# Waiting instructions dropped, the attention layer's maxima split over steps, and one sigmoid per group in the gated layer

**Trace summary.** The page is one execution under the profiler, slowest core; times in us unless marked ns, Lnnn a source line. Parts: engine busy times, 40 slices in busy tenths (PEclk is TensorE's granted clock), DMA queues, the critical chain, the costliest instruction groups (busy, mean ns, idle before and its releaser), DMA issues. The chain is left out here.

```text
span 5976.5 us, 65859 instructions
## 1 busy us (share of the span) xinstructions
PE 3147.5 (53%) x15785; PEld 2580.1 (43%) x15785; DVE 3115.5 (52%) x8346; ACT 1482.0 (25%) x2846; POOL 3389.3 (57%) x3531
## 2 busy tenths in 40 slices
PE   6434444434454444444445777777778535443433
PEld 4333434334344333333333666666666434433332
DVE  6556655555587555544444555555555435433334
ACT  2222222222212000001112444444444311111112
POOL 2555655656521666666663555555555466666664
PEclk8666766667766555556667888889888755555556
DMA  3555665666641111112224555555555411111111
GB/s 88 143 159 162 171 177 164 173 170 171 176 114 39 45 46 47 46 51 57 58 57 81 139 140 139 139 141 142 140 138 144 83 48 49 50 50 49 50 49 39
DMA packets 533638, 615.94 MB, mean 103 GB/s; under 512 B 95885, under 2 KB 418126, under 8 KB 533264
## 3 DMA queue, kind: packets, MB, share of 16 engines
q0 software_dynamic: 141168, 347.22, 22.1%
q1 hardware_dynamic: 392096, 264.52, 16.8%
HBM read 527.32 MB, written 84.05 MB: 102 GB/s over the span
## 5 line engine op out<-in xcount | busy, mean ns | idle before, releaser
L813 POOL DMA_INDIRECT G<-tab,SRC x2640 | 2550.6, 966 | 1896.9 <-issue 756.6
L1583 DVE TENSOR_TENSOR ACCR<-ACCR,PSA 128x128 f32 (+2 forms) x3488 | 1112.8, 319 | 1333.0 <-remote 843.7
L1042 PE MATMUL PSA<-G,S 128*128 128x128 f32 x3326 | 762.1, 394 | 598.1 <-issue 394.8
L877 POOL DMA_INDIRECT G<-tab,MV x783 | 739.9, 945 | 379.2 <-issue 224.0
L1042 PEld LDWEIGHTS PSA<-G,S 128*128 128x128 f32 x3326 | 660.7, 291 | 670.0 <-issue 656.0
L1042 PE MATMUL PSA<-FLG,S 128*128 128x256 f32 x1760 | 527.0, 452 | 271.8 <-DVE FLG L2172 263.8
L1042 PEld LDWEIGHTS PSA<-FLG,S 128*128 128x128 f32 x1760 | 383.1, 224 | 482.1 <-DVE FLG L2172 362.4
L1183 PE MATMUL PB<-QTR,ST 128*128 x1792 | 341.8, 351 | 353.3 <-issue 148.4
L1183 PEld LDWEIGHTS PB<-QTR,ST 128*128 128x128 f32 x1792 | 301.1, 254 | 387.9 <-issue 386.7
L1566 DVE TENSOR_TENSOR S<-PB,REL 128x512 f32<-128x512 f32 x664 | 454.8, 685 | 5.8
L2172 DVE TENSOR_TENSOR FLG<-G,PB 128x512 f32<-128x512 f32 x220 | 150.3, 683 | 466.0 <-ACT PB L1408 416.3
(11 more groups left out here) (416 smaller groups left out, 4346.0 us busy)
## 6 DMA issues: line engine op xcount, KB each, us to landing
mvd<-G SPq DMA_DIRECT2D x224, 256.0 KB
MV<-mvd SPq DMA_DIRECT2D x224, 256.0 KB
SCR<-in_ea_t SPq DMA_DIRECT2D x880, 64.0 KB
G<-tab,SRC POOLq DMA_INDIRECT x2640
S<-relt SPq DMA_DIRECT2D x224, 128.0 KB
SCR<-reld SPq DMA_DIRECT2D x220, 128.0 KB
G<-tab,MV POOLq DMA_INDIRECT x783
tab<-SCR SPq DMA_DIRECT2D x57, 128.0 KB
```

The source lines that it names most:

```text
L813: nc.gpsimd.indirect_dma_start(out=rows[:, slot, j, :], out_offset=None, in_=table, in_offset=bass.IndirectOffsetOnAxis(ap=SRC[:, k:k + 1] ...
L877: nc.gpsimd.indirect_dma_start(out=whole_rows(q, j), out_offset=None, in_=tab1, in_offset=bass.IndirectOffsetOnAxis(ap=SRCALL[:, k:k + 1], ...
L1042: last = nc.tensor.matmul((PSA if banks is None else banks)[:, par, j, 0:width], S[:, slot, j, :], rhs(j), start=True, stop=True)
L1583: v_.tensor_tensor(rows, rows, banks[:, par, j, 0:width], ALU.add).then_inc(s["rows_added"], 1)
```

**Old kernel.**

| what | value |
|---|---|
| time, median of 3 runs | 6022.19 us (6019.68 to 6031.85) |
| the profiled execution's own time | 5978.27 us |
| its span | 5976.5 us |
| instructions in the profile | 65859 |
| TensorE matmuls, busy | 3147.5 us (53%) |
| VectorE, busy | 3115.5 us (52%) |
| ScalarE, busy | 1482.0 us (25%) |
| GpSimd, busy | 3389.3 us (57%) |
| granted TensorE clock, mean | 0.695 |

**Task.**

```python
# first layer (attention, 8 heads), h = relu(layernorm(x))
a    = (k[src] @ rel_att * q[dst]).sum(-1) * rel_pri * inv_sqrt_d   # per edge and head
m    = v[src] @ rel_msg
ae   = exp(a - segment_max(a, dst)[dst])
h_agg = segment_sum(m * (ae / segment_sum(ae, dst)[dst]), dst)
...
# third layer (gated), h = relu(layernorm(x))
gates = sigmoid(h[src] @ W_src + h[dst] @ W_dst + edge_attr @ W_edge)
out   = segment_sum(h[src] @ W_msg * gates, dst) / max(segment_sum(gates, dst), 1e-6)
x     = x + out + h @ W_root + b_root + h
```

**Modification.**

`maxima` becomes five pieces (k = 0, 2 and 4 do VectorE work, k = 1 and 3 are TensorE's `ends` and `carries`), called from five successive steps of the loop, the last being the one before the hook; `exponentials` stays at the hook. VectorE's order within a step changes: the reduction of the scores moves ahead of the last row add, the weighting of the messages behind it. `film` and `breaks` move one iteration earlier. In the gated layer the second sigmoid is gone and the product reads the gates from RHS; the squared distances are written in place. All over the kernel waits that another wait already implies are left out.

```diff
         LAG = sz.part_iters + 1
         hooks = [m * sz.part_iters + LAG for m in range(PARTS)]
+
+        PART_STEPS = sz.part_iters * UNROLL
+        PIECES_FROM = LAG * UNROLL - 5
+
+        def piece(i, u):
+
+            m, k = divmod(i * UNROLL + u - PIECES_FROM, PART_STEPS)
+            return (m, k) if 0 <= m < PARTS and k < 5 else (None, None)
...
@@ -742,7 +750,6 @@
         SRCPM = FLG[:, HC:2 * HC].bitcast(I32)
         SRCTMP = FLG[:, 2 * HC:3 * HC].bitcast(I32)
         RELROW = SCR[:, 0:512].bitcast(BF16).rearrange("p (r e) -> p r e", r=2)
-        FAR = SCR[:, 512:1024]
         EA = SCR[:, 1024:3072].rearrange("p (r j e) -> p r j e", r=RING, j=QUAD)
...
             def step(i, u):
                 q, slot, turn, v = at(i, u, 0)
                 if live(q):
-                    wait(sp, gated["pre_done"], q - RING + 1)
-                    wait(sp, gated["far_known"], q - 1)
+                    wait(sp, gated["st_made"], q - 1)
                     sp.dma_start(RELROW[:, v % 2, :], reld.rearrange("(q r) e -> q (r e)", r=QUAD)[bass.ds(q, 1), :]
                                  .to_broadcast([P, QUAD * P])).then_inc(rel_loaded[v % 2], 16)
...
-        def pe_agg(pe, n, q, slot, par, rhs, width, banks=None, depth=2):
+        def pe_agg(pe, n, q, slot, par, rhs, width, banks=None):
             s = ps[n]
-            pe.wait_ge(s["onehot_ready"], q + 1)
-            wait(pe, s["rows_added"], (q + 1 - depth) * QUAD)
             for j in range(QUAD):
                 last = nc.tensor.matmul((PSA if banks is None else banks)[:, par, j, 0:width], S[:, slot, j, :], rhs(j), start=True, stop=True)
             last.then_inc(s["agg_done"], 1)
@@ -1070,12 +1075,13 @@
...
                                                 QT[:, bass.ds(where, 1), :].rearrange("p o d -> p (o d)"), start=k == 0, stop=k == 1)
@@ -1128,7 +1134,9 @@
                     last.then_inc(reckoned, 1)
                 _, deep, round_, _ = at(i, u, 0, DEEP)
                 pe.wait_ge(s["gathered"][deep], (round_ + 1) * 64)
-                pe_agg(pe, 2, q, slot, slot, lambda j: G1[:, deep, j, :], D, PSQ, BEHIND + 1)
+                if not hist:
+                    pe.wait_ge(s["onehot_ready"], q + 1)
+                pe_agg(pe, 2, q, slot, slot, lambda j: G1[:, deep, j, :], D, PSQ)
...
         @block.tensor
@@ -1166,20 +1174,29 @@
                     last = nc.tensor.matmul(dst, lhs, rhs, start=True, stop=True)
                 last.then_inc(hop_out, 1)
+            def ends(m):
+                pe.wait_ge(s["grp_copied"], (m + 1) * sz.chunk)
+                wait(pe, w["grp_copied"], m * sz.chunk - 1)
+                hop((FMAX[:, sz.span - 1:sz.span], ident[:, :], ENDS[:, 0:P]), (FMAX2[:, 0:1], ident[:, :], ENDS[:, P:2 * P]))
+
             def carries(m):
-                pe.wait_ge(s["grp_copied"], min((m + 1) * sz.chunk + 1, sz.groups))
                 wait(pe, w["grp_copied"], m * sz.chunk)
-                hop((FMAX[:, sz.span - 1:sz.span], ident[:, :], ENDS[:, 0:P]), (FMAX2[:, 0:1], ident[:, :], ENDS[:, P:2 * P]))
                 hop((CLINE(2), small[0:1, 3:4], CARRIES[:, 0:1]), (CLINE(3), small[0:1, 3:4], CARRIES[:, 1:2]))
-                pe.wait_ge(exp_in, m + 1)
             def step(i, u, scores, messages):
+                m, k = piece(i, u)
+                if k == 1:
+                    ends(m)
+                if k == 3:
+                    carries(m)
                 q, slot, turn, v = at(i, u, -1)
                 if scores and valid(q):
-                    pe.wait_ge(s["st_made"], q + 1)
                     wait(pe, s["multiplied"], q - 1)
                     blocks = registers(pe, BROW, q, NB)
+                    pe.wait_ge(s["st_made"], q + 1)
                     for j in range(QUAD):
+                        if j == 1:
+                            pe.wait_ge(ps[0]["gathered"][slot], gathered_by(q, slot, turn))
                         last = nc.tensor.matmul(QD[v % 2][:, j, :], ST[:, v % 2, j, :],
...
                         wait(pe, s["grp_copied"], sz.groups)
+                    if i in hooks and u == 0:
+                        pe.wait_ge(carries_read, hooks.index(i) + 1)
                     nc.tensor.transpose(AEP, ATS[:, (v // 4) % 2, :], ident[:, :]).then_inc(w["grp_turned"], 1)
...
                     hop((CLINE(5), CLINE(4)[:, 24:24 + HEADS], HOP[:, 0:HEADS]))
-                if isinstance(i, int) and i == LAG - 1 and u == UNROLL - 1:
+                if isinstance(i, int) and i == LAG - 2 and u == UNROLL - 1:
                     for n in range(2):
                         hop(*((BRKC[:, n * PARTS + k:n * PARTS + k + 1], ident[:, :], BREAKS[:, k * P:(k + 1) * P]) for k in range(PARTS)))
-            layer0_steps(pe, step, carries)
+            layer0_steps(pe, step)
...
                     blocks = registers(pe, BROW, q, NB)
                     pe.wait_ge(ea_loaded[slot], (turn + 1) * 64)
-                    wait(pe, s["gate_done"], 2 * (q - 1))
                     for j in range(QUAD):
                         nc.tensor.matmul(QD[v % 2][:, j, :], EA[:, slot, j, :], W[:, 4 * D:5 * D], start=j == 0, stop=False,
...
             def spread_rows(q, turn, v):
                 act.wait_ge(rel_loaded[v % 2], (turn + 1) * 16)
-                nc.scalar.activation(FAR, RELROW[:, v % 2, :], ACT.Square, bias=minus_p).then_inc(s["far_known"], 1)
-                wait(act, s["pre_done"], q - 1)
+                far = RELROW[:, v % 2, :]
+                nc.scalar.activation(far, far, ACT.Square, bias=minus_p).then_inc(s["far_known"], 1)
                 act.wait_ge(s["far_known"], q + 1)
-                nc.scalar.activation(ST[:, v % 2, :, :].rearrange("p j e -> p (j e)"), FAR, ACT.Relu, bias=1.0, scale=-1.0
+                nc.scalar.activation(ST[:, v % 2, :, :].rearrange("p j e -> p (j e)"), far, ACT.Relu, bias=1.0, scale=-1.0
                                      ).then_inc(s["st_made"], 1)
             def step(i, u):
                 q, slot, turn, v = at(i, u, -1)
                 if live(q):
                     act.wait_ge(s["pre_done"], q + 1)
-                    wait(act, ps[3]["agg_done"], q - 1)
                     nc.scalar.activation(RHS[:, v % 2, :, D:2 * D], QD[v % 2], ACT.Sigmoid).then_inc(s["gate_done"], 1)
-                    wait(act, s["multiplied"], q)
-                    nc.scalar.activation(GATEP, QD[v % 2], ACT.Sigmoid).then_inc(s["gate_done"], 1)
                 q, slot, turn, v = at(i, u, 1)
                 if live(q):
-                    wait(act, s["st_made"], q)
                     spread_rows(q, at(i, u, 1, 2)[2], v)
...
             def onehot(n, q, slot):
-                if n == 1:
-                    wait(dve, ps[1]["agg_done"], q - 1)
-                else:
-                    wait(dve, ps[n]["agg_done"], q - RING + 1)
                 rel = RELALL if n == 4 else REL
                 return v_.tensor_tensor(S[:, slot, :, :], bc(IOTAP, [P, QUAD, P], 1),
                                         rel[:, bass.ds(q * QUAD, QUAD)].unsqueeze(2).to_broadcast([P, QUAD, P]),
@@ -1573,13 +1586,15 @@
                 s = ps[n]
                 if not (on and (0 <= q < WLIVE if n == 4 else (valid if n == 1 else live)(q))):
                     return lambda j: None
+                wait(dve, s["rows_added"], q * QUAD)
                 blocks = registers(dve, BROWW if n == 4 else BROW, q, NB)
                 def add(j):
                     rows = acc[:, bass.ds(blocks[j], 1), :].rearrange("p o d -> p (o d)")
                     if j == 0:
                         dve.wait_ge(s["agg_done"], q + 1)
-                    wait(dve, s["rows_added"], q * QUAD + j)
+                    else:
+                        dve.wait_ge(s["rows_added"], q * QUAD + j)
                     v_.tensor_tensor(rows, rows, banks[:, par, j, 0:width], ALU.add).then_inc(s["rows_added"], 1)
...
-            def maxima(m):
-
-
-                dve.wait_ge(s["grp_copied"], (m + 1) * sz.chunk)
-                wait(dve, exp_out, m)
+            def maxima(m, k):
...
+                if k == 0:
+                    dve.wait_ge(s["grp_copied"], (m + 1) * sz.chunk)
+                    wait(dve, exp_out, m)
+                    c(v_.tensor_tensor_scan(FMAX, ahead, at_m, 2 * NEG, ALU.add, ALU.max))
+                    c(v_.tensor_tensor_scan(FMAX2[:, ::-1], behind[:, ::-1], at_m[:, ::-1], 2 * NEG, ALU.add, ALU.max))
+                    dve.sem_inc(hop_in, 1)
+                    hops[0] += 1
+                if k == 2:
+                    wait(dve, w["grp_copied"], m * sz.chunk)
+                    dve.wait_ge(hop_out, hops[0])
+                    c(v_.tensor_copy(TOP.rearrange("o k (h t) -> o k h t", h=HEADS)[:, :, :, 1:GROUP + 1],
+                                     ENDS.rearrange("o (k t h) -> o k h t", k=2, h=HEADS)))
+                    c(v_.tensor_copy(lines(top[0])[:, :, 0:1], carry))
+                    c(v_.tensor_tensor_scan(run[0], BRK[:, m, 0, :], top[0], 4 * NEG, ALU.add, ALU.max))
```

(113 more changed lines are left out.)

**Predicted.** The prediction saw no engine kept full, two stages paced by hand-overs and the others by gather issue. It summed 6022 - 125 (maxima) - 45 (second sigmoid) - 15 (fewer instructions) = 5837 us, range 5730 to 5960.

**Outcome.** Run time went down by 2.6%.

The changed kernel takes 5863.79 us (median of 4 runs, 5859.65 to 5873.31) against 6020.93 us for the kernel before (4 runs, the three told of ahead and one more, 6018.37 to 6031.85): ratio 0.9738, 95% interval 0.972 to 0.9755, so 157 us or 2.6% faster. The forecast was 5837 us, range 5730 to 5960.

What follows compares the result with a forecast made beforehand.

Steps and rivals of the forecast that it cites:

- the split of the attention layer's maxima: Attention layer: cutting the maxima into five pieces hides the round trips; half of TensorE's 250 us wait, 125 us off.
- The factor of one half: Attention layer: share of TensorE's about 250 us of hand-over waits, for 13 or so parts, counted as saved: 125 us.
- The second sigmoid: Gated layer: dropping it hands the gates over 0.59 us earlier in 80 waits; 47 us, scaled up 58, counted as 45.
- The waits left out: Whole kernel: the dropped waits were already met in order, so they cost only their dispatch.
- thinner pauses of all engines: Whole kernel: if all-engine pauses are instruction fetches, fewer instructions thin them; 15 us off.
- other stages hardly move: Stages other than the attention and gated layers: paced by gather issue, so they hardly move; no time counted.
- The way to a slower time: Attention layer: scans inside VectorE's steps delay product and row adds, TensorE's new waits add bubbles; about 6,060 us, slower 0.06.
- 20 steps of 1 us: Attention layer, slower case: 20 steps each 1 us longer per part than is hidden would give about 6,060 us.

**Why the prediction was right, with each of its terms off in size.**

**The main cause is the split of the attention layer's maxima.** Putting the block back and leaving all else as changed costs 96 us of the 157. The forecast named it first and counted 125 us: half of the 250 us that TensorE waited for VectorE at the block's two hand-overs. The mechanism was right; that term was too large by 29 us. The factor of one half was a guess. With the maxima left out altogether the kernel took 5852.19 us beside 5863.79, so the whole block had about 108 us on the path (5959.91 - 5852.19; about 100 by the ratios to the kernel before, which was run beside each). The rest of the waits was covered by other work. Part of that cover is seen in the timeline of the kernel before: the gathers run ahead, and GpSimd goes on through the first third of a block (it issues until 558.9 us of a block that runs from 555.7 to 566.4). In all 14 blocks together, 180 us, GpSimd stood 131 us, and it stands 40% of the layer even in the changed kernel. The wait of an engine inside the chain is an upper bound of the gain. GpSimd feeds the layer; its total wait for the product fell from 372.9 to 303.8 us, by 69 us, where the layer lost 80 us in the two profiles. That fall was not to be read from the kernel before.

**The second sigmoid.** The forecast took 80 waits of 0.59 us in 1,200 us, scaled them to the layer and rounded 58 down to 45. Putting the second sigmoid back costs 52 us. The mechanism was half stated. The product starts 0.49 us earlier per group, not 0.59, because two sigmoids overlap a little in the timeline (0.49 us between their starts); this happens in all 220 groups, 108 us of which about half came out as time. The product's idle time, from which the forecast worked, stayed as it was (466.0 and 465.4 us). With an unread sigmoid put behind the first, so that the hand-over stays early and ScalarE's work is back, the kernel lost 18 us, or 30 us by the ratios. So a third or more of the gain is ScalarE's freed time, which the sum did not have, and the rest the earlier hand-over; the shares are not resolved better than that. TensorE's same matmuls in this layer were also busy 32 us less than with both sigmoids, at a mean granted clock of 0.90 in place of 0.88; no run tells this from the rest. That the gates now come from SBUF gave nothing: the product takes 692 ns beside 686. By the Trainium skill, page "VectorE: DVE Perf Modes", section "The TRN2 errata — SBUF-src ops pay a fixed extra latency per instruction", an fp32 `tensor_tensor` of 512 elements takes (512 + 151)/0.96 = 691 ns, and its section "Why PSUM operands drop a tier" holds an fp32 operation with a PSUM operand to the 1x rate, which is the rate of that formula too. By these rules the trace agrees: 692 ns from SBUF, and no gain from leaving PSUM.

**The waits left out.** The forecast called them already met and gave 15 us for thinner pauses of all engines, if those were instruction fetches. Putting 3,703 of them back costs 27 us, so the term was too small, and its reason fell. The pauses of the attention layer (stretches over 2.5 us in which TensorE, VectorE and ScalarE all stand, worked out from the trace) are 50 with 263 us in the kernel after and 49 with 274 us with all waits back: fewer instructions did not thin them. Only 15 of the 64 pauses of the kernel before overlap an instruction-fetch packet; some 20 would by chance (an estimate from 90 such packets in the layer's 1,513 us and pauses of 5.9 us on average). So the 27 us may be the dispatch of the waits, the price that the forecast put at nothing, but that was not measured by itself, and in which layer it is lost the traces do not resolve: the gated layer, 19 us longer with the waits back, differs by 15 us between kernels in which nothing of it was changed.

**That other stages hardly move** held: between all waits back and all left out they differ by 5 us.

**The way to a slower time**, the pieces' scans delaying every VectorE step, did not come about: with no maxima at all the kernel is within the interval of the changed one. Its price does not come out either: 20 steps of 1 us in 14 parts are 280 us, which on top of 5837 us gives 6117 us and not 6060.

Sum: 125 + 45 + 15 = 185 us forecast, 157 measured. The forecast is 27 us off in the total, within its range, and there its errors partly cancel: one term is too large by 29, the others are too small by 7 and 12, and the three measured parts add to 175 us, 18 more than the whole. That they add to more could mean that where one stall is taken away another behind it is laid bare, but with intervals of some 10 us on each part it is not shown.

What bounds the attention layer now stays open. It takes 1423 to 1436 us in the four kernels that have the split (the changed one, and those with the waits, the second sigmoid or an unread sigmoid put back) and 1425 us in the one without maxima. In the changed kernel and without maxima VectorE is busy 61% and 54% of it, GpSimd 60% in both, and the DMA share is 0.67 in both. The pauses take up what is freed: 263 us of them in the changed kernel, 378 us when the maxima are left out (353 us with the block back, in a layer 81 us longer). What ends them was not isolated.

**What to carry to other kernels.**

A serial chain that crosses engines and sits between two steps can be cut at its crossings and spread over the steps; here VectorE did the same work in the same time and the kernel gained 96 us, all but some 12 us of what leaving the chain out altogether would give. The waits of an engine that stands in the chain are an upper bound of such a gain: TensorE's 250 us were worth 96 us, because other work and the buffers' lead cover part of them. An engine's wait put to one releaser can shrink while its idle time does not; here the product's total before and after was the same although the layer had become 52 us shorter. To learn whether something still costs, leave it out: that tells hidden work from work on the path, which a busy share cannot.

**What the runs showed of the hardware.**

Semaphore waits that another wait already implies are nearly free but not quite when they are instructions of their own: putting 3,703 of them back cost 27 us, 7.3 ns of the kernel's time each. Most waits are not such instructions: in the kernel after 15,318 other instructions carry one, and 2,788 stand by themselves.

TensorE's matmuls can end well after the profile draws their end. In the kernel before, a hop's matmuls are drawn until 586.2 us, and VectorE, which waits for their semaphore, goes on at 592.73 us; the semaphore's updates of that hop, of the row sums ahead of it and of the matmuls behind it come within 0.13 us of each other (592.70 for the hop, 592.66 for the row sums, which are drawn until 580.9 us, and 592.79 us). The idle time before VectorE's next operation is told as ended by something remote:

```profile
592.73 0.17 DVE L1980 TENSOR_SCALAR small<-PB 128x8 f32<-128x8 f32 x1 [7.32 <-remote]
```

So this "remote" wait hides time in which TensorE had not really finished. By the Trainium skill, page "Perfetto Trace Analysis", section "Summary: the profiler window per engine type", TensorE's end in a profile is an estimate, unlike VectorE's and ScalarE's; the trace agrees, with a gap of 6.5 us between the hop's drawn end and its update. Why TensorE was held then, no run here shows.
